# A graph network's build stage: edge weights in one VectorE operation per row, flags from the table, row work moved

### What does this kernel compute?

```
for r in range(12):
    mask = edge_type == r
    num = segment_sum(where(mask[:, None], x[src], 0), dst)
    cnt = segment_sum(mask, dst)
    out = out + (num / maximum(cnt, 1)[:, None]) @ W[r]
```

### What does the change do?

The type one-hots, their product with the looked-up parts and the reduction become four operations, one per row, which compare, multiply and accumulate. The running sums read their flag from the table `same` by a register's offset, and no copy of it is made. Running sums come one pair of one-hots later than they did, and all work on rows stands behind the last of them. TensorE waits for `l0_w` where it waited for `l0_sel`. Lanes without an edge fetch row 3125 of p (zeros) in a later stage, where they fetched row 0; one operation becomes two for it. Core of the diff:

```diff
-            for k in range(2):
-                V.tensor_scalar(frow[:, k], rr_f[:, :, k], 0.0, None, ALU.max).then_inc(S("frow"), 1)
+            V.tensor_scalar(frow[:, 0], rr_f[:, :, 0], 0.0, None, ALU.max).then_inc(S("frow"), 1)
+            link(V.tensor_scalar(frow[:, 1], rr_f[:, :, 1], 0.0, float(N + 1), ALU.is_lt, ALU.mult))
+            V.tensor_tensor(frow[:, 1], frow[:, 1], rr_f[:, :, 1], ALU.add).then_inc(S("frow"), 1)
...
-                    if k == 0:
-                        dve.wait_ge(S("bl_same"), u + 1)
...
-                    V.scalar_tensor_tensor(out=b_acc[:, k, :], in0=b_acc[:, (k - 1) % AT, :], scalar=b_same[:, u4 % 2, k:k + 1],
+                    V.scalar_tensor_tensor(out=b_acc[:, k, :], in0=b_acc[:, (k - 1) % AT, :], scalar=same[:, bass.ds(u * AT + k, 1)],
...
-                running(0)
                 if n is not None:
                     wait_count(dve, S("bl_mm"), (n - 1) * 2 if not isinstance(n, int) or n > 1 else 0)
-                for k in range(1, 4):
-                    hot(b_oS, slm, 2 * k - 2)
-                    hot(b_oS, slm, 2 * k - 1)
+                for k in range(3):
+                    hot(b_oS, slm, 2 * k)
+                    hot(b_oS, slm, 2 * k + 1)
                     running(k)
                 hot(b_oS, slm, 6)
                 hot(b_oD, dlm, 0)
-                running(4)
+                running(3)
                 hot(b_oD, dlm, 1)
                 hot(b_oD, dlm, 2)
+                running(4)
+                hot(b_oD, dlm, 3)
+                hot(b_oD, dlm, 4)
+                running(5)
+                hot(b_oD, dlm, 5)
+                hot(b_oD, dlm, 6)
+                running(6)
                 if x is not None:
...
                     V.tensor_scalar(l_oDT[:, b % 2, :], l_row[:, b % 2, :], pcol[:], None, ALU.is_equal).then_inc(S("l0_tr"), 1)
-                running(5)
                 if y is not None:
                     dve.wait_ge(S("l0_g"), y + 1)
-                    dve.wait_ge(S("l0_oT"), y + 1)
-                    wait_count(dve, S("l0_w"), y)
-                    V.tensor_tensor(l_g, ps[:, 6 + y4 % 2, 0:H * 3 * R].rearrange("p (k j r) -> p k j r", k=H, j=3),
-                                    l_oT[:, y4 % 2].unsqueeze(2).to_broadcast([P, H, 3, R]), ALU.mult).then_inc(S("l0_sel"), 1)
-                hot(b_oD, dlm, 3)
-                hot(b_oD, dlm, 4)
-                if y is not None:
-                    dve.wait_ge(S("l0_sel"), y + 1)
                     wait_count(dve, S("l0_ys"), y - 1)
-                    V.tensor_reduce(l_w[:, y4 % 2, :], l_g.rearrange("p k j r -> p k (j r)"), AX.X, ALU.add).then_inc(S("l0_w"), 1)
-                running(6)
-                hot(b_oD, dlm, 5)
-                hot(b_oD, dlm, 6)
+                    wait_count(dve, S("l0_w"), y - 1)
+                    for k in range(H):
+                        last = V.scalar_tensor_tensor(out=l_g[:, y4 % 2, k], in0=iota[:, 0:R].unsqueeze(1).to_broadcast([P, 3, R]),
+                                                      scalar=tyr[:, bass.ds(y * H + k, 1)],
+                                                      in1=ps[:, 6 + y4 % 2, k * 3 * R:(k + 1) * 3 * R].rearrange("p (j r) -> p j r", j=3),
+                                                      op0=ALU.is_equal, op1=ALU.mult, accum_out=l_w[:, y4 % 2, k:k + 1])
+                    last.then_inc(S("l0_w"), 1)
                 if x is not None:
-                    wait_count(dve, S("l0_sel"), x - 1)
-                    V.tensor_tensor(l_oT[:, b % 2], tyr[:, bass.ds(x * H, H)].unsqueeze(2).to_broadcast([P, H, R]),
-                                    iota[:, 0:R].unsqueeze(1).to_broadcast([P, H, R]), ALU.is_equal).then_inc(S("l0_oT"), 1)
                     wait_count(dve, S("l0_sc"), x - 3)
                     onehots(l_oD[:, x4, :], iota[:], dlr, x * H, H).then_inc(S("l0_o"), 1)
-                if n is not None:
-                    wait_count(dve, S("bl_acc"), n * AT if not isinstance(n, int) or n else 0)
-                    V.tensor_scalar(b_same[:, b % 2, :], same[:, bass.ds(n * AT, AT)], 0.0, None, ALU.add).then_inc(S("bl_same"), 1)
...
-                    wait_count(pe, S("l0_sel"), x - 1)
+                    wait_count(pe, S("l0_w"), x - 1)
```

More of the change, by code:

```diff
@@ L367, in build @@
         b_acc = ring.take(P, AT * P).rearrange("p (k n) -> p k n", k=AT)
-        b_same = ring.take(P, 2 * AT).rearrange("p (b k) -> p b k", b=2)
         l_row = ring.take(P, 2 * HE, bf16).rearrange("p (b n) -> p b n", b=2)
@@ L372, in build @@
         l_w = ring.take(P, 2 * H).rearrange("p (b k) -> p b k", b=2)
-        l_oT = ring.take(P, 2 * H * R).rearrange("p (b k r) -> p b k r", b=2, k=H)
-        l_g = ring.take(P, H * 3 * R).rearrange("p (k j r) -> p k j r", k=H, j=3)
+        l_g = ring.take(P, 2 * H * 3 * R).rearrange("p (b k j r) -> p b k j r", b=2, k=H, j=3)
         l_oD = ring.take(P, 4 * HE).rearrange("p (b n) -> p b n", b=4)
@@ L1050, in build @@
                 n, _, _ = stage_of(i, b, 0, MA)
-                u, u4, _ = stage_of(i, b, 1, MA)
+                u, _, _ = stage_of(i, b, 1, MA)
                 x, x4, _ = stage_of(i, b, 0, MR)
```

### Where does the old version spend its time?

One profiled execution on the slowest core, in us unless ns is written; L12 is line 12 of the kernel. 1 busy time (PEld: TensorE's weight loads), 2 busy tenths in 40 slices (PEclk: granted clock), 3 DMA queues, 4 the chain that ended last, 5 costly groups with the idle time before them and its releaser, 6 DMA issues. The chain is left out here.

```text
span 6108.4 us, 124685 instructions
## 1 busy us (share of the span) xinstructions
PE 3699.5 (61%) x25739; PEld 2411.2 (39%) x25792; DVE 3802.2 (62%) x15318; ACT 977.6 (16%) x2590; POOL 3001.7 (49%) x3363
## 2 busy tenths in 40 slices
PE   3544444445555555556727777766777778667666
PEld 1433333333444444443225555532555554322222
DVE  7755565657999999985625555534666664442332
ACT  1000000001111111110002222211544440000000
POOL 0688888885666666662777777710333330000000
PEclk9999999997555555556756767687899985578888
DMA  1111111116444444464538888983666765357766
GB/s 39 27 26 26 27 27 27 27 32 134 117 118 117 117 117 118 117 104 140 199 103 258 258 258 259 246 251 128 190 194 194 195 179 122 90 227 316 281 257 247
DMA packets 899070, 902.34 MB, mean 148 GB/s; under 512 B 333619, under 2 KB 802547, under 8 KB 898651
## 3 DMA queue, kind: packets, MB, share of 16 engines
q1 hardware_dynamic: 587670, 684.02, 35.5%
q0 software_dynamic: 93040, 100.96, 9.4%
q10 hardware_dynamic: 218240, 115.91, 6.5%
HBM read 641.55 MB, written 257.96 MB: 147 GB/s over the span
## 5 line engine op out<-in xcount | busy, mean ns | idle before, releaser
L538 POOL DMA_INDIRECT slots<-small x800 | 999.2, 1249 | 239.1 <-issue 239.1
L579 POOL DMA_INDIRECT F<-p_d,srci x832 | 823.2, 989 | 221.7 <-issue 190.7
L570 POOL DMA_INDIRECT F<-y_d,NR x832 | 804.6, 967 | 222.7 <-issue 191.9
L1669 PE MATMUL ps<-WK 25*125 25x25 f32 x1600 | 343.6, 381 | 404.5 <-DVE WK L883 404.5
L1801 PE MATMUL ps<-WK,xb 128*64 128x512 bf16 (+3 forms) x2057 | 513.4, 373 | 123.2 <-DVE rest L1195 46.9
L1064 DVE SCALAR_TENSOR_TENSOR WK<-WK,ps 128x128 f32<-128x128 f32 x1407 | 478.5, 340 | 65.4 <-PE ps L1726 59.8
L1669 PEld LDWEIGHTS ps<-WK 25*125 25x125 f32 x1600 | 338.8, 326 | 425.9 <-DVE WK L883 220.4
L1745 PE MATMUL ps<-WK 128*128 128x64 f32 x1664 | 408.3, 427 | 135.9 <-issue 93.9
L1955 PE MATMUL ps<-F,WK 128*128 128x64 bf16 x4224 | 404.8, 220 | 82.3 <-DVE WK L1046 36.9
L1726 PE MATMUL ps<-WK 128*128 128x128 bf16 x1407 | 186.0, 310 | 435.9 <-DVE WK L1069 435.9
L587 POOL TENSOR_TENSOR WK<-WK 128x256 bf16<-128x256 f32 x208 | 148.2, 712 | 599.1 <-ACT WK L1547 599.0
(11 more groups left out here) (383 smaller groups left out, 7692.5 us busy)
## 6 DMA issues: line engine op xcount, KB each, us to landing
WK<-A_sd SPq DMA_DIRECT2D x125, 832.0 KB, 7.8
WK<-A_sd SPq DMA_DIRECT2D x125, 768.0 KB, 7.7
WK<-dlrow_d SPq DMA_DIRECT2D x624, 128.0 KB, 3.2
A_sd<-WK SPq DMA_DIRECT2D x804, 64.0 KB
WK<-A_ds SPq DMA_DIRECT2D x50, 832.0 KB, 7.8
h_d<-WK ACTq DMA_DIRECT2D x208, 192.0 KB
WK<-h_d SPq DMA_DIRECT2D x208, 192.0 KB, 3.7
g_d<-WK POOLq DMA_DIRECT2D x208, 192.0 KB
```

Of the source, the lines that this page charges most:

```text
L538: nc.gpsimd.indirect_dma_start(out=slots, out_offset=bass.IndirectOffsetOnAxis(ap=idx[:, b, k:k + 1], axis=0), in_=rec[:, b, k, :], in_off ...
L570: nc.gpsimd.indirect_dma_start(out=l_y[:, n % 4, k, :], out_offset=None, in_=table, in_offset=bass.IndirectOffsetOnAxis(ap=yidx[:, n * H + ...
L579: nc.gpsimd.indirect_dma_start(out=pgr[:, n % 3, k, :], out_offset=None, in_=p_d, in_offset=bass.IndirectOffsetOnAxis(ap=srci[:, n * H + k ...
L1669: last = nc.tensor.matmul(ps[0:ET, 5 + b, k * NB:(k + 1) * NB], ohT[:, b, k * ET:(k + 1) * ET], cg[:, b, k * NB:(k + 1) * NB], start=True, ...
```

### How fast was the old version?

| | before |
|---|---|
| time, median of 3 runs | 6110.94 us |
| profiled execution, its own time | 6110.07 us |
| its span | 6108.4 us |
| VectorE (DVE) busy, whole span | 3802.2 us (62%) |
| VectorE busy, 2000 to 2200 us | 190.22 of 200 us |
| TensorE (PE) busy, 2000 to 2200 us | 105.73 of 200 us, granted clock 0.50 |
| GpSimd (POOL) busy, 2000 to 2200 us | 131.76 of 200 us |
| ScalarE (ACT) busy, 2000 to 2200 us | 34.06 of 200 us |
| share of the DMA engines, 2000 to 2200 us | 0.47 |

### What was expected?

The prediction took VectorE to bound the stage building the block matrix and relation weights: 6111 us, less 60 us over 201 steps, plus 2 us once, gives about 6053 us, between 6025 and 6090 us.

### What happened to the run time?

The edit cost 2.8% of the run time.

The changed kernel takes 6283.6 us (median of 4 runs, 6281.02 to 6287.11) beside 6111.82 us before (6107.94 to 6113.96): ratio 1.0282, 95% interval 1.0264 to 1.0300, so 172 us slower where 58 us faster was forecast. The profiled execution has a span of 6285.5 us.

The account below looks back on a forecast made before the run.

Parts of the forecast that it names:

- VectorE bounds the stage, and what it saves there moves the end one for one: Stage building block matrix and relation weights: VectorE nearly without a gap, 201 steps, about 1235 us; every later stage starts after.
- The wait of 0.30 us for the block products goes: VectorE's idle time before each first running sum, waiting for TensorE, should go, as block products start before the row work.
- Each accumulating operation holds VectorE for 0.18 us, four for 0.72 us: Added per step: four accumulating operations on 36 columns, 0.27 - 0.09 = 0.18 us each, accumulator read hidden.
- The price for the other side: Each of the four accumulating operations takes 0.35 us, 1.40 us against 1.02 us removed, adding 76 us.
- The step falls from 6.14 to 5.84 us: One VectorE step, first running sum to the next, falls by about 0.30 us; 201 steps save about 60 us.
- The two additional operations on 896-column fields cost some 2 us once: Two additional operations on the 896-column fields, paid once and not per step, add some 2 us.
- What is removed and added is the sum of VectorE's operations: Per step: one-hots, product, reduction, flag copy and wait out, 1.02 us; four accumulating operations in, 0.72 us.
- the likely case: The whole kernel ends at 6053 us, between 6025 and 6090 us; faster by over 0.2%: chance 0.88.
- the strongest way to a slower kernel: Unhidden accumulator read, PSUM operands and register addresses make each accumulating operation 0.35 us; end 6189 us; slower: chance 0.05.

### Why was the prediction wrong?

The forecast was 6053 us (6025 to 6090), from a VectorE step of 5.84 us in place of 6.14 us in 201 steps. The measured time is 6283.6 us.

**The main cause is instruction fetch.** The change makes VectorE's loop body 311 instructions long where it was 262. At the place that it has in the program, a body of that length no longer stays in VectorE's instruction memory from one pass to the next. So VectorE stands still for about 3.7 us at each of 48 returns to the loop's start (178 us in all) and for 0.2 to 0.3 us within each pass, and instruction packets go from 63 to 304. With 64 inert instructions ahead of the stage, which move the body and leave it as it is, the same changed kernel takes 6065.5 us, with 65 packets. The running sums, first the kernel before, then the one after, then the one after with the body moved (count, durations in ns, first and last start):

```profile
L1064 DVE SCALAR_TENSOR_TENSOR WK<-WK,ps x1407: 327/339/349, 1488.3 to 2724.9; 128x128 f32<-128x128 f32 x176
```

```profile
L1061 DVE SCALAR_TENSOR_TENSOR WK<-WK,NR,ps x1407: 332/343/349, 1490.1 to 2892.9; 128x128 f32<-128x128 f32 x176
```

```profile
L1063 DVE SCALAR_TENSOR_TENSOR WK<-WK,NR,ps x1407: 329/335/350, 1496.3 to 2693.1; 128x128 f32<-128x128 f32 x176
```

From the first to the last running sum the stage takes 1236.6 us before (1488.3 to 2724.9), 1402.8 us after (1490.1 to 2892.9) and 1196.8 us after and moved (1496.3 to 2693.1): the fetches cost 206.0 us, 4.2 us a pass, and the change itself brings 39.8 us. 206.0 less 39.8 is 166.2 us of the 172 us measured; the rest lies outside these marks. The old kernel stalls in the same way when its body is lengthened to 331 instructions by inert waits alone (6366.6 us, 304 packets), and no longer when that body is moved by 64 instructions (6173.1 us, 64 packets).

The Trainium skill, "Runtime: NRT & Kernel Launch", section "Instruction fetch mechanics", states that an engine's instruction memory is a FIFO of 32 KiB (512 instructions) for most engines, and that "a taken branch whose target isn't in the current 2-page window forces a DMA fetch of the target page before execution can continue". The trace agrees: an idle stretch of 3.61 us stands exactly at the branch back, two packets start within it, and 4.9 packets come in a pass. The page gives blocks of 16 KiB. Here every packet that the instruction queue 14 brought in this stage is 8192 bytes, and in the kernel before two of them started 12.6 us, some 130 instructions, apart; for this stage the measured size holds.

Step by step:

- *VectorE bounds the stage, and what it saves there moves the end one for one.* Right, in both directions: the stage's 166 us and the kernel's 172 us go together.
- *The wait of 0.30 us for the block products goes.* Right: between 1600 and 2400 us no wait of VectorE for TensorE is left.
- *Each accumulating operation holds VectorE for 0.18 us, four for 0.72 us.* Right: 0.17 and 0.69 us. The price for the other side, 0.35 us each, did not come.
- *The step falls from 6.14 to 5.84 us.* Too much: without the fetches, in the kernel with the body moved, it is 5.94 us, so 0.20 us less and not 0.30 us. The sum left out small delays that are spread over one-hots; the row's transposed one-hot, for one, holds the engine for 0.33 us in a step looked at, where it was 0.27 us before. What makes them was not resolved. That kernel saves 35 us, 40 us of it in the stage less some 6 us for the inert instructions ahead, where 58 us was forecast.
- *The two additional operations on 896-column fields cost some 2 us once.* The time is right, the count is not: one operation became two. The first running sum starts 1.8 us later (1488.3 and 1490.1 us).
- *What is removed and added is the sum of VectorE's operations* (1.02 us out, 0.72 us in, a step). This is the step that failed. It counted operations and waits, and not the instructions of a pass: the 49 additional ones, 33 of which are no operation of the engine at all and never busy in the profile, made VectorE fetch its loop anew in each pass at the place that the loop has. That cost stood at nothing without a reason, and measured 206 us. Neither the likely case nor the strongest way to a slower kernel (6189 us) had a term for it.

That the flags were to blame would have been an easy story: with the flags copied as before, the changed kernel takes 6076.1 us. But with 28 inert instructions ahead of the stage, that same kernel takes 6292.4 us.

### What carries over to other kernels?

Before an unrolled loop gets more operations, or more addresses from registers, count the instructions of one pass for each engine: here a body of 311 instructions was fetched anew in each pass at one place and kept at another, and the fetching cost 4.2 us a pass, about five times the 0.8 us that the change saved. Counted from the start of the body's first block of 128 instructions, a start that was only guessed, the eight kernels run kept up to 376 and fetched anew from 389 on. If an engine idles once a pass with "issue" as the reason, look at the instruction queue's packets in the profile, and move the body or shorten it before you judge any operation in it. And an undo of one part that brings the time back does not name that part as the cause as long as it also changes the program's length; shift the code as a control.

### What did the runs show of the hardware?

- Place matters as much as length: 64 instructions that run once and stand outside the loop made the changed kernel 218 us faster by the medians (6283.6 to 6065.5 us, of which about 11 us are the difference between the two sets of runs of the kernel before), and 28 made the changed kernel with its flags copied as before 216 us slower (6076.1 to 6292.4 us).
- In the runs made the loss was all or nothing. Bodies of 291, 311 and 331 instructions that do not stay all end at 304 packets, those that stay at 64 or 65; where they do not stay, a return costs about 3.6 to 4.2 us of idle time.
- An accumulating operation on 36 columns with an operand in PSUM holds VectorE for 0.17 us, and its accumulator read (0.08 us in the trace) is hidden behind the next one.
- The changed kernel with VectorE's loop over two steps a pass in place of four, 160 instructions long and with a slot address worked out in registers, fetches nothing anew (63 packets) but takes 6.16 us a step, beside 5.94 us with four steps a pass and the body moved. Where the 0.22 us come from is not shown; the additional register work is the likely reason.
